# One shared prologue for the two parts of a recurrence-then-graph kernel, weights split by two engines, rows loaded in eight pieces

**Trace summary.** How to read it: one execution, slowest core, us unless ns; L and a number is a source line. 1 busy time by engine, 2 the same in 40 slices (tenths; PEclk the granted TensorE clock), 3 DMA queues, 4 the chain that set the end, 5 groups by cost and what they waited for, 6 DMA issues and landing times. The chain is left out here.

```text
span 6601.0 us, 347077 instructions
## 1 busy us (share of the span) xinstructions
PE 6139.3 (93%) x146092; PEld 4962.6 (75%) x146092; DVE 4856.6 (74%) x26672; ACT 2691.4 (41%) x11278; POOL 231.8 (4%) x1036
## 2 busy tenths in 40 slices
PE   5999999999999999999999999999996999999999
PEld 4888888888888888888888888888884555555555
DVE  6777777777877777777778777777774765556667
ACT  1444444444444444444444444444442333333333
POOL 0000000000000000000000000000000000000000
PEclk6656565666656565655556665656566999999999
DMA  2000000000000000000000000000001110100111
GB/s 68 11 17 11 17 20 11 17 11 17 11 20 11 17 11 17 11 20 17 11 17 11 17 14 17 11 17 11 17 14 70 39 33 31 34 33 29 37 39 36
DMA packets 65446, 143.27 MB, mean 22 GB/s; under 512 B 7440, under 2 KB 7440, under 8 KB 63888
## 3 DMA queue, kind: packets, MB, share of 16 engines
q1 hardware_dynamic: 63888, 120.88, 5.9%
HBM read 87.04 MB, written 33.82 MB: 18 GB/s over the span
## 5 line engine op out<-in xcount | busy, mean ns | idle before, releaser
L565 PEld LDWEIGHTS psum<-mem,w1m_hi 128*128 128x128 f16 x32768 | 1816.3, 102 | 418.6 <-DVE mem L404 388.4
L565 PEld LDWEIGHTS psum<-hid,w2t_hi 128*128 128x128 f16 x32768 | 1827.7, 102 | 340.3 <-DVE hid L514 330.2
L565 PE MATMUL psum<-mem,w1m_hi 128*128 128x24 bf16 x32768 | 1926.3, 181 | 166.9 <-DVE mem L404 63.9
L565 PE MATMUL psum<-hid,w2t_hi 128*128 128x24 bf16 x32768 | 1966.9, 181 | 94.0 <-DVE hid L514 30.3
L565 PE MATMUL psum<-hid,w2t_lo 128*128 128x24 bf16 x32768 | 1946.3, 179 | 0.3 <-issue 0.3
L565 PE MATMUL psum<-mem,w1m_lo 128*128 128x24 bf16 x32768 | 1906.3, 179 | 0.0
L565 PEld LDWEIGHTS psum<-hid,w2t_lo 128*128 128x128 f16 x32768 | 1851.2, 103 | 0.4 <-issue 0.4
L565 PEld LDWEIGHTS psum<-mem,w1m_lo 128*128 128x128 f16 x32768 | 1830.4, 103 | 0.0
L344 ACT ACTIVATE hid<-pre_sum 128x16 f32<-128x16 f32 x4096 | 873.6, 216 | 950.4 <-DVE pre_sum L507 949.5
L507 DVE TENSOR_REDUCE pre_sum<-psum 128x16 f32<-128x64 f32 x4096 | 883.4, 223 | 412.1 <-PE psum L565 412.1
L514 DVE TENSOR_TENSOR hid<-hid 128x16 f32<-128x16 f32 x8192 | 995.8, 170 | 27.5 <-issue 8.9
(11 more groups left out here) (212 smaller groups left out, 7083.6 us busy)
## 6 DMA issues: line engine op xcount, KB each, us to landing
xa<-in_x SPq DMA_DIRECT2D x72, 256.0 KB, 4.2
rows_l<-x SPq DMA_DIRECT2D x9, 2048.0 KB, 9.8
xc<-in_x SPq DMA_DIRECT2D x68, 256.0 KB, 3.7
x<-xo SPq DMA_DIRECT2D x65, 256.0 KB, 2.9
xr<-x SPq DMA_DIRECT2D x64, 256.0 KB, 2.8
out<-o SPq DMA_DIRECT2D x64, 256.0 KB, 2.0
adj_sb<-in_adj SPq DMA_DIRECT2D x1, 4096.0 KB, 13.2
adj_m<-in_adj SPq DMA_DIRECT2D x1, 4096.0 KB, 22.2
```

Of the source, the lines that this page charges most:

```text
L565: last = nc.tensor.matmul(banks[m // per][:, at:at + W], w[i][:, k, m * P:(m + 1) * P], parts[:, k, :, :], start=first and m % per == 0 an ...
```

**Old kernel.**

| | before |
|---|---|
| time, median of 3 runs | 6601.44 us (6598.61 to 6603.17) |
| the profiled execution | 6602.74 us, its span 6601.0 us |
| mean granted TensorE clock over the span | 0.689 |
| busy share of the span | PE 93%, PEld 75%, DVE 74%, ACT 41%, POOL 4% |
| loads of the second part's weights issued | 4998 to 4999.5 us |
| first product of the second part's loop | 5083.8 us |

**Reference program.**

```python
def reference(x, adj, b1, W2, b2, W_lang, W_grav, W_V, W_O, gate_logit, log_sigma):
    h = relu(layernorm(x))                       # x: 8 x 1024 x 512, adj: 1024 x 1024
    def step(memory, token):                     # 1024 steps, one after the other
        z = concat([token, memory], -1)
        z = gelu(z @ adj.T + b1)                 # adj serves as W1
        proposed = z @ W2.T + b2
        g = sigmoid(proposed)
        return memory * (1 - g) + proposed * g
    x = x + all_memories(step, h)
    h = relu(layernorm(x))
    z_l, z_g, v = h @ W_lang.T, h @ W_grav.T, h @ W_V.T
    A_l = relu(cosine(z_l, z_l)) * not_eye       # per batch, 1024 x 1024
    A_g = exp(-dist2(z_g) / (2 * sigma**2)) * not_eye
    K = w * row_normalised(A_l * adj) + (1 - w) * row_normalised(A_g * adj)
    return x + (K @ v) @ W_O.T
```

**Patch.** The preparation of the second part's weights moves into the first part's prologue: the tiles `wT` and their scales live for the whole kernel, the four raw matrices are loaded into tiles that the recurrence does not use yet, and the second part starts with its rows. The first prologue now begins with the rows of chunk 0, loads `adj` behind them, and puts 16 of the 24 transposing jobs between the products of the first `pre` chunk. Each job's high part is written by ScalarE, its low part by VectorE, over four PSUM banks in place of eight; ScalarE also takes the eviction of `pre`. TensorE makes 24 transposes of the identity into a piece of PSUM that nobody reads, ahead of the recurrence loop. The second part's rows are loaded in 8 loads of 256 KB, each with its own semaphore, in the prologue and in the loop. `layer_norm`, `row_stats`, `row_means`, `normal_row` and `hT_second` are unchanged but for their place and the semaphore that they wait on.

```diff
--- before.py
+++ after.py
@@ -74,6 +74,11 @@
         ident = sb(ctx, "ident", [P, P])
         off_diag = sb(ctx, "off_diag", [P, P])
         ones = sb(ctx, "ones", [P, P])
+        wT = [[sb(ctx, f"wT_{w}_{n}", [P, KD, D], F16) for n in ("hi", "lo")] for w in ("lang", "grav", "vo")]
+        wmax_g = sb(ctx, "g_wmax", [P, 3])
+        wmax_all_g = sb(ctx, "g_wmax_all", [P, 3])
+        sc = sb(ctx, "g_scales", [P, 3])
+        isc = sb(ctx, "g_inv_scales", [P, 3])
 
...
@@ -121,96 +126,8 @@
         const_set, const_ready = sem("const_set"), sem("const_ready")
         wmax_ready, wmax_all = sem("wmax_ready"), sem("wmax_all")
         wt_ps_ready, wt_hi_done, wt_done = sem("wt_ps_ready"), sem("wt_hi_done"), sem("wt_done")
...
-
-            @block.gpsimd
-            def _(pool):
-                pool.memset(ident[:, :], 0.0).then_inc(const_set, 1)
-                pool.memset(ones[:, :], 1.0).then_inc(const_set, 1)
-                pool.wait_ge(const_set, 2)
-                pool.affine_select(ident[:, :], ident[:, :], [[-1, P]], ALU.not_equal, 1.0, base=0,
-                                   channel_multiplier=1).then_inc(const_ready, 1)
-                pool.affine_select(off_diag[:, :], ones[:, :], [[-1, P]], ALU.not_equal, 0.0, base=0,
-                                   channel_multiplier=1).then_inc(const_ready, 1)
-                pool.wait_ge(wmax_ready, 2)
-                pool.partition_all_reduce(TWO_W, wmax[:, :], P, bass.bass_isa.ReduceOp.absmax).then_inc(wmax_all, 1)
...
-                    dve.wait_ge(dve_link, n_link[0])
-
-                dve.wait_ge(adj_in, 16)
-                nc.vector.tensor_reduce(wmax[:, 0:1], adj_sb[:, :, :], AX.XY, ALU.max,
-                                        apply_absolute_value=True).then_inc(wmax_ready, 1)
-                dve.wait_ge(w2_in, 16)
-                nc.vector.tensor_reduce(wmax[:, 1:2], w2_sb[:, :, :], AX.XY, ALU.max,
-                                        apply_absolute_value=True).then_inc(wmax_ready, 1)
-                dve.wait_ge(wmax_all, 1)
-
-                e = TWO_W.bitcast(I32)
-                s = scl[:, 2:4].bitcast(I32)
-                inv = scl[:, 4:6]
-                link(nc.vector.tensor_single_scalar(e, e, EXP_MASK, ALU.bitwise_and))
-                link(nc.vector.tensor_scalar(e, e, float(87 << 23), None, ALU.max))
-                link(nc.vector.tensor_scalar(s, e, -1.0, float(268 << 23), ALU.mult, ALU.add))
-                link(nc.vector.tensor_scalar(inv.bitcast(I32), e, float(-(14 << 23)), None, ALU.add))
-                link(nc.vector.tensor_tensor(INV_S12, INV_S12, INV_S2, ALU.mult))
-                link(nc.vector.tensor_scalar(HALF_INV_S2, INV_S2, 0.5, None, ALU.mult))
-                link(nc.vector.tensor_tensor(S12, S1, S2, ALU.mult))
-                dve.wait_ge(bias_in, 32)
-                link(nc.vector.tensor_scalar(b1c[:, :], b1c[:, :], S12, None, ALU.mult))
-                link(nc.vector.memset(mem[:, :, :, :], 0.0))
-                link(nc.vector.memset(new[:, :, :, :], 0.0))
-                link(nc.vector.memset(factors[:, :, :, :], 0.0))
-                link(nc.vector.memset(factors[:, :, :, 2], 0.5))
-                link(nc.vector.memset(addends[:, :, :, :], 0.0))
-                for n, (what, k, m) in enumerate(jobs):
-                    dve.wait_ge(wt_ps_ready, n + 1)
-                    src = bank[n % 8][:, :]
-                    parts, at, s = {"w1t": (w1t, m * P, S1), "w1m": (w1m, m * P, S1), "w2": (w2t, 0, S2)}[what]
-                    hi, lo = (w[:, k, at:at + 512] for w in parts)
-                    nc.vector.tensor_scalar(hi, src, s, None, ALU.mult).then_inc(wt_hi_done, 1)
-                    dve.wait_ge(wt_hi_done, n + 1)
-                    nc.vector.scalar_tensor_tensor(lo, src, s, hi, ALU.mult, ALU.subtract).then_inc(wt_done, 1)
+        scale_set, raw_in, vo_ps = sem("scale_set"), sem("raw_in"), sem("vo_ps")
+        preset = sem("preset")
...
+            adj_sb = sb(tmp, "adj_sb", [P, KH, H])
+            wmax = sb(tmp, "wmax", [P, 2])
+            w2_sb = pre[:, 1, :, :].rearrange("p (k a) t -> p k (a t)", k=KD)
+            raw_o = sb(tmp, "raw_o", [P, KD, D])
+            raw = [hist[:, :, :], xo[:, :, :], xc[:, :, :], raw_o[:, :, :]]
+            woT = adj_sb[:, :, :].rearrange("p m k -> p (m k)")[:, 0:KD * D].rearrange("p (k d) -> p k d", d=D)
+
+            TOKEN_JOBS, JOBS = 8, 24
...
+
+            def job_bank(n):
+                return bank[(0, 1, 6, 7)[n % 4]] if n < VO else bank[2 + n - VO]
+
+            def job_parts(n):
+                if n >= VO:
+                    return [w[:, n - VO, :] for w in wT[2]], sc[:, 2:3]
+                what, k, m = jobs[n]
+                if what in ("lang", "grav"):
+                    g = int(what == "grav")
+                    return [w[:, k, :] for w in wT[g]], sc[:, g:g + 1]
+                parts, at, scale = {"w1t": (w1t, m * P, S1), "w1m": (w1m, m * P, S1), "w2": (w2t, 0, S2)}[what]
+                return [w[:, k, at:at + 512] for w in parts], scale
@@ -272,10 +217,20 @@
 
             @block.sync
             def _(sp):
-                for first in range(2):
-                    sp.wait_ge(x_used, first * JT)
-                    for j in range(JT):
-                        sp.dma_start(xa[:, j, :], rows(x, first, j)).then_inc(x_in, 16)
+                for j in range(JT):
+                    sp.dma_start(xa[:, j, :], rows(x, 0, j)).then_inc(x_in, 16)
+                sp.dma_start(adj_sb[:, :, :], adj.rearrange("(m p) k -> p m k", p=P)).then_inc(adj_in, 16)
+                sp.dma_start(w2_sb, W2.rearrange("(m p) k -> p m k", p=P)).then_inc(w2_in, 16)
+                with nc.allow_non_contiguous_dma(reason="1536 words, once"):
+                    sp.dma_start(b1c[:, :], b1.rearrange("(m p) -> p m", p=P)).then_inc(bias_in, 16)
+                    sp.dma_start(b2c[:, :], b2.rearrange("(m p) -> p m", p=P)).then_inc(bias_in, 16)
+                sp.wait_ge(x_used, JT)
+                for j in range(JT):
+                    sp.dma_start(xa[:, j, :], rows(x, 1, j)).then_inc(x_in, 16)
+                for n, w in enumerate((W_lang, W_grav, W_V, W_O)):
+                    sp.dma_start(raw[n], w.rearrange("(m p) k -> p m k", p=P)).then_inc(raw_in, 16)
...
@@ -302,6 +257,18 @@
 
             @block.gpsimd
             def _(pool):
+                pool.memset(ident[:, :], 0.0).then_inc(const_set, 1)
+                pool.memset(ones[:, :], 1.0).then_inc(const_set, 1)
+                pool.wait_ge(const_set, 2)
+                pool.affine_select(ident[:, :], ident[:, :], [[-1, P]], ALU.not_equal, 1.0, base=0,
+                                   channel_multiplier=1).then_inc(const_ready, 1)
+                pool.affine_select(off_diag[:, :], ones[:, :], [[-1, P]], ALU.not_equal, 0.0, base=0,
+                                   channel_multiplier=1).then_inc(const_ready, 1)
+                for n, (most, own) in enumerate(((TWO_W[:, 0:1], wmax[:, 0:1]), (TWO_W[:, 1:2], wmax[:, 1:2]),
+                                                 (wmax_all_g[:, 0:2], wmax_g[:, 0:2]),
+                                                 (wmax_all_g[:, 2:3], wmax_g[:, 2:3]))):
+                    pool.wait_ge(wmax_ready, (1, 2, 4, 5)[n])
+                    pool.partition_all_reduce(most, own, P, bass.bass_isa.ReduceOp.absmax).then_inc(wmax_all, 1)
                 pool.memset(hist[:, :, :], 0.0).then_inc(hist_done, START)
                 with pool.Fori(0, NCH) as c:
@@ -317,23 +284,45 @@
                 act.sem_inc(fill_done, START)
                 act.sem_inc(mem_ready[0], START)
                 act.sem_inc(mem_ready[1], START)
-
+                act.wait_ge(preset, 5)
                 nc.scalar.activation(table[:, :], mem[:, 0, 0, 0:1], ACT.Gelu)
+
+                def take_tokens(n, k, into, ps):
+                    act.wait_ge(tok_ps_ready, n * KD + (k + 1))
+                    nc.scalar.activation(into[0][:, k, :], ps, ACT.Relu).then_inc(tok_hi_ready, 1)
+
+                def high_part(n):
+
+                    (hi, lo), scale = job_parts(n)
+                    act.wait_ge(wt_ps_ready, n + 1)
+                    nc.scalar.activation(hi, job_bank(n), ACT.Copy, scale=scale).then_inc(wt_hi_done, 1)
+
+                for k in range(KD):
+                    take_tokens(0, k, tok[0], bank[2 + k])
+                act.wait_ge(scale_set, 1)
+                for n in range(TOKEN_JOBS):
+                    high_part(n)
+                act.wait_ge(scale_set, 2)
                 act.reg_load(half_inv_s2, HALF_INV_S2[0:1, :].bitcast(I32))
                 act.reg_load(inv_s12, INV_S12[0:1, :].bitcast(I32))
                 act.reg_load(s2, S2[0:1, :].bitcast(I32))
-
-                def take_tokens(n, k, into, ps):
-                    act.wait_ge(tok_ps_ready, n * KD + (k + 1))
-                    nc.scalar.activation(into[0][:, k, :], ps, ACT.Relu).then_inc(tok_hi_ready, 1)
-
-                for n in range(2):
```

(264 more changed lines are left out.)

91 lines of the change are left out of this document (9 added, 82 removed).

**Estimate beforehand.** The prediction took two serial prologues to bound the kernel where the change acts: 6601.4 us, less 65 behind the recurrence, plus 14 ahead of it, gives 6550 us, with 6524 to 6570 as the range.

**Outcome.** The kernel now needs 1.1% less time.

| | before | after |
|---|---|---|
| time, median | 6600.6 us (6598.61 to 6603.17) | 6527.3 us (6526.4 to 6529.91) |
| ratio | | 0.9889, 95% interval 0.9872 to 0.9907 |
| span of the profiled execution | 6601.0 us | 6524.7 us |
| mean granted TensorE clock | 0.689 | 0.693 |

The change took 73 us, 1.1%, off the kernel's time. The two traces divide the span at four points: the first of the 1024 copies to `hist` (one for each step of the recurrence), the last of them, and the first product of the second part's loop.

The account below looks back on a forecast made before the run.

Parts of the forecast that it names:

- The term that missed: First prologue, ahead of the recurrence: net +12 us, and 2 us for the tail of the 24 transposes, 14 us added.
- The second prologue: Behind the recurrence: with all weight work removed, the second part's first loop product comes near 5019 instead of 5084, 65 us less.
- What the second part's weights cost in the first prologue: Ahead of the recurrence: the 55.5 us stage less 12 high parts of 0.74 us, about 46 us; transposes' tail 2 us.
- the 2 us for the transposes: First prologue, ahead of the recurrence: the tail of the 24 transposes adds 2 us.
- What the new order saves on the first part's own work: First prologue: about 14 us from normalisation under adj's load, 12 from 16 jobs' high parts, 8 from the second normalisation.
- The recurrence: Inside the recurrence: nothing changes; at a mean clock of 0.58 it makes 169 history copies in 800 us.
- The rival named beside the forecast: Low clock and PSUM stalls lengthen first prologue 30 us; recurrence loses full-clock bursts, 25 us; about 6605 us; no separate chance.

**Why the forecast was right in direction and too small in size.**

The forecast was 6550 us, 51 us less than before, with 6524 to 6570 as its range. Measured were 6527.3 us, 73 us less. The gain has two causes. The first prologue's new order saves 44.3 us of the first part's own work: with that prologue changed alone, and the second part's weights left behind the recurrence, the kernel took 6562.0 us, some 40 us less than before. Moving the second part's weights, with its rows in eight loads, brings the rest: the second prologue is 64.6 us shorter, and 32.0 us of that is paid back in the first. The term that missed is the first prologue, which was to grow by 14 us (48 added, 34 taken off) and shrank by 12.2 (32.0 added, 44.3 taken off). The weights moved into a first prologue of the old order were not tried.

**The second prologue: right in its sum, in part by luck.** The step was that, with the weight work gone from behind the recurrence, the second part's first product comes 65 us earlier. Measured: from the last history copy of the recurrence to that product 91.6 us before and 27.0 us after, 64.6 us less. Inside the sum two terms were off and made each other good. Of the eight rows' statistics one was to stand behind the loads, and five did, 3.29 us of them. But the load that the last wait is for landed 11.9 us behind the last history copy, where the forecast's times put the end of the loads at some 14.7. So the statistics ended 15.3 us behind that copy, where the forecast's terms make 15.4. Where the first prologue alone was changed and the weights stayed behind the recurrence, this stretch was 90.8 us. Of the gain 5.1 us come from the eight loads: with one load the stretch was 32.0 us, as the load then takes 9.65 us and 4.84 us of statistics wait for it, where the eight loads leave 3.29 us behind the last wait.

**What the second part's weights cost in the first prologue: forecast 48 us, measured 32.0.** That is the first history copy at 115.1 us with them and 83.1 without. The forecast took over the whole stage between the arrival of the weights and the row statistics, 55.5 us, less 12 high parts, and added 2 us for the transposes. But part of that stage was not weight work. VectorE's timeline before shows it behind the first two weight reductions:

```profile
5011.81 4.48 DVE L913 TENSOR_REDUCE g_wmax<-rows_l 128x1 f32<-128x2048 f32 x2 [17.25 <-DMA rows_g<-in_L_gnn_W_O]
5023.04 1.71 DVE L918 TENSOR_TENSOR adj_m<-adj_m,off_diag 128x128 f32<-128x128 f32 x8 [6.75 <-DMA adj_m<-in_adj]
```

VectorE waited 6.75 us for `adj` and masked it for 1.71 us, and went on to the gate's scalars, in front of the weights; all of that stayed in the second part, where it now runs beside TensorE's first products and nothing ahead of them waits for it. With 0.8 us of gate work (five operations of 0.15 to 0.16 us) and 2.0 us on the product (16.0 us before, 14.0 after), and with the 2 us for the transposes, which end 3.6 us ahead of the loop's first product and cost nothing, this is 13 of the 16 us missed. Another 1.3 us are constants that VectorE wrote behind the last weight (5066.0 to 5067.3 us) and that also stayed in the second part. The rest was not divided.

**What the new order saves on the first part's own work: forecast 34 us, measured 44.3** (127.35 to 83.10 us, with the first prologue changed alone). The forecast had the rows' normalisation under the load of `adj`, the high parts of 16 jobs (a job is the transposing and splitting of one piece of a weight), and the second normalisation. It left out the high parts of the 8 jobs ahead of the products (8 x 0.74 = 5.9 us), and it took the remaining jobs for bare high parts, where in truth their low parts run under the products too (16 x 0.75 = 12 us). Together these are 18 us, more than the 10 us missed, so some of the savings counted here are smaller than their estimates; no run tells which. Two runs give the worth of the two ideas. With all high parts on VectorE, those of the second part's weights too, the prologue was 18.7 us longer. With the 16 jobs ahead of the products and not between them it was 12.8 us longer.

**The recurrence: right by its number, not by its reason.** The step was that nothing changes inside it, and it is 4864.9 us before and 4865.0 after. But it was not safe. Without the 24 transposes the same recurrence took 4882.9 us and the kernel 6540.8: each of the loop's seven jumps back took 10.0 to 10.8 us in place of 7.4 to 7.9. With the transposes moved to the idle time behind the first rows it was 4865.6 in the one execution traced, although TensorE then stood idle for 6 us ahead of the loop and entered it at a granted clock of 0.50. So neither the clock nor the work of the transposes ahead of the loop is what keeps the jumps short; their place in TensorE's instructions is what is left. Nor does the clock at the entry cost anything that can be seen: entered at 0.50 or 1.00, the first 64 steps end within 0.1 us of each other. Two things stay open. The other three executions of that kernel were 5 to 13 us slower and have no trace. And with the first prologue changed alone, transposes included, the jumps took 8.1 to 10.0 us within one execution, so the length of the pause does not hang on the layout of the code alone.

The Trainium skill, in "Runtime: NRT & Kernel Launch", section "Instruction fetch mechanics", says that instructions come in blocks of 16 KiB, 256 instructions, and that a taken branch to a target outside the window held must wait for its block. The trace agrees: the profile counts 1178 instruction packets of 19.30 MB in all on one queue, 16.4 KB each, and TensorE pauses for 2.8 to 3.3 us at each of the seven jumps. In the kernel without the transposes one packet of that queue starts between 716.88 and 718.90 us, where TensorE resumes and then halts again; in the kernel after one starts between 718.60 and 719.30 us, and TensorE works on. That the second pause of the kernel without the transposes, after 19 products and their 19 weight loads, is a block border close behind the jump's target, and that the 24 transposes with their 24 weight loads move it, is argued from this and not shown; no run varied the number of instructions in small steps.

The rival named beside the forecast, a slower first prologue and a recurrence that loses full clock, did not come: the mean granted clock is 0.693 after 0.689. But a loss in the recurrence near the size named there (25 us) was close at hand: 18 us without the transposes, through the jumps.

**What to carry to other kernels.**

A new order inside a stage can be worth as much as taking a stage away: here it saved 44.3 us, and moving the weights 32.6 net (64.6 less 32.0). When a stage is moved, divide its time by what the moved work itself does: waits and side work that stood in front of it may stay behind, and the stage is then cheaper in its new place (32 us, not 48). Work that one engine does for tiles which another makes is best put between long products of TensorE; here 16 such jobs cost 12.8 us more when they stood ahead of the products. And when code is added or taken away ahead of a long unrolled loop, compare the steps at its jump back, not only its mean step: here the kernel was 13.5 us slower when 24 idle transposes were taken out.

**What the runs showed of the hardware.**

- At the jump back of a loop of 128 steps TensorE stood idle for about 3 us, and all seven such steps took 7.4 to 7.9 us in place of 4.74. Without the 24 transposes ahead of the loop a second pause of 2.1 to 2.8 us came on top on TensorE, and with the high parts on VectorE one of 1.3 to 2.4 us on VectorE, with the code of the loop unchanged.
- With the first prologue changed alone, the pause at the jump was 2.9 to 3.3 us at four jumps and 4.5 to 4.7 us at three, within one execution.
- Products of 24 columns in a chain of dependent steps did not gain visibly from TensorE's clock at the entry: half or full clock at the entry (0.50 and 1.00 in the window from 106 to 110 us) made 0.1 us in 64 steps.
- The fp32 product of `W_V` and `W_O` took 16.0 us in the kernel before, where the clock was 0.77 and 1.00 in its two windows of 10 us, and 14.0 us at 1.00 throughout.
